# Order of the layers, the replication and the tanh in the last four feed-forward stages of a vision-transformer block

### Which function is being tuned?

```python
def _coupling_net(h, w1, b1, w2, b2, w3, b3, w4, b4):
    h = _gelu(h @ w1 + b1)          # 256 -> 256
    h = _gelu(h @ w2 + b2)          # 256 -> 128
    h = _gelu(h @ w3 + b3)          # 128 -> 64
    return jax.nn.sigmoid(h @ w4 + b4)   # 64 -> 1

def _twist(x):
    o_r, o_i, p_r, p_i = jnp.split(x, 4, axis=-1)
    return jnp.concatenate([p_r, -p_i, -o_r, o_i], axis=-1)

gf = _global_net(x.mean(axis=1, keepdims=True), ...)
out = x
for _ in range(3):
    tf = _coupling_net(out, ...)
    combined = 0.7 * gf + 0.3 * tf
    coupling = 0.1 + adaptive_range * (combined - 0.5) * 2.0
    out = out + coupling * _twist(out)
...
h = h + _ffn(_layernorm(h), ...)
```

### What was edited?

Stages 8 to 11 get loops of their own. On TensorE layer 4 is put directly behind layer 3 (before: behind the first half of the next stage's layer 2), and the replication of a stage is split by pair: its first half stands between the two halves of the next stage's layer 2, its second half behind the next stage's layer 3. On ScalarE the tanh is put behind the next stage's two first gelus of the first pair; both second-layer gelus come after the first-layer gelus of the second pair. Stages 0 to 7 call the two halves of the replication one after the other.

```diff
+        SHORT = 8
@@ ScalarE
-            for j in range(1, len(STAGES)):
+            for j in range(1, SHORT):
                 fill, end = LATER.get(j, ((), ()))
                 gelu3(*STAGES[j])
...
+            for j in range(SHORT, len(STAGES)):
+                gelu3(*STAGES[j])
+                if j + 1 < len(STAGES):
+                    gelu1(*STAGES[j + 1], 0)
+                tanh(*STAGES[j])
+                if j + 1 < len(STAGES):
+                    gelu1(*STAGES[j + 1], 1)
+                    gelu2(*STAGES[j + 1], 0)
+                    gelu2(*STAGES[j + 1], 1)
@@ TensorE
-            def replicate(i, cyc, G):
-
-                b, c = TB0[G], 2 * G
+            def replicate(i, cyc, G, e):
+
+                b, c = TB0[G], 2 * G + e
                 if cyc == 0:
                     pe.wait_ge(kap_ready[G], i * CYCLES + 1)
-                    spread(b[1], kap[:, G, 0, :], c)
-                    spread(b[2], kap[:, G, 0, :], c + 1)
+                    spread(b[1 + e], kap[:, G, 0, :], c)
                 elif cyc == 1:
                     pe.wait_ge(rs2_ready[G], 2 * i + 2)
-                    spread(b[1], rs2[:, G, 0, :], c)
-                    spread(b[2], rs2[:, G, 1, :], c)
-                    spread(b[0], rs2[:, G, 0, :], c + 1)
-                    pe.wait_ge(scaled[c], 4 * i + 3)
-                    spread(b[1], rs2[:, G, 1, :], c + 1)
+                    spread((b[1], b[0])[e], rs2[:, G, 0, :], c)
+                    if e:
+                        pe.wait_ge(scaled[2 * G], 4 * i + 3)
+                    spread((b[2], b[1])[e], rs2[:, G, 1, :], c)
@@
-            for j in range(1, len(STAGES)):
+            for j in range(1, SHORT):
...
-                replicate(*STAGES[j])
+                replicate(*STAGES[j], 0)
+                replicate(*STAGES[j], 1)
                 later(end)
+            for j in range(SHORT, len(STAGES)):
+                layer3(*STAGES[j])
+                if j > SHORT:
+                    replicate(*STAGES[j - 1], 1)
+                layer4(*STAGES[j])
+                if j + 1 < len(STAGES):
+                    layer2(*STAGES[j + 1], 0)
+                    replicate(*STAGES[j], 0)
+                    layer2(*STAGES[j + 1], 1)
```

More of the change, by code:

```diff
@@ L1857, in _ @@
             layer1_all(0, "b", 2)
-            replicate(0, 0, 0)
+            replicate(0, 0, 0, 0)
+            replicate(0, 0, 0, 1)
             layer2(0, 0, 1, 0)
```

### What did one profiled run look like?

How to read it: one execution, slowest core, us unless ns; L and a number is a source line. 1 busy time by engine, 2 the same in 40 slices (tenths; PEclk the granted TensorE clock), 3 DMA queues, 4 the chain that set the end, 5 groups by cost and what they waited for, 6 DMA issues and landing times.

```text
span 489.9 us, 11333 instructions; the slowest of 8 cores (485.4 to 489.9 us)
## 1 busy us (share of the span) xinstructions
PE 440.2 (90%) x4016; PEld 369.1 (75%) x4016; DVE 369.5 (75%) x923; ACT 325.1 (66%) x780; POOL 275.3 (56%) x426
## 2 busy tenths in 40 slices
PE   4988899999999999999999999998699889898750
PEld 4987789889898898898988877877588567575420
DVE  4766966979879779798797997687785587178784
ACT  1165778877877788788777887955645665556340
POOL 9456484775957858759668779563661000350042
PEclk9997999999999999999999897889889999999985
DMA  8434252453434524522323314333000000022003
GB/s 229 141 98 106 67 148 46 119 126 81 118 78 114 130 46 120 129 76 69 78 68 79 70 46 110 70 81 75 3 1 1 1 0 1 0 69 66 0 30 104
DMA packets 26721, 36.67 MB, mean 75 GB/s; under 512 B 2264, under 2 KB 22184, under 8 KB 26664
## 3 DMA queue, kind: packets, MB, share of 16 engines
q1 hardware_dynamic: 26664, 35.93, 29.2%
HBM read 11.13 MB, written 3.23 MB: 29 GB/s over the span
## 4 chain that ended last, share of the span: by engine, by line
PE 48%; DVE 22%; ACT 13%; POOL 7%; issue 6%; DMA 2%; SPq 0%; DVEq 0%; POOLq 0%; ACTq 0%
PE ps L1337 13%; PE ps L1747 8%; DVE mx L1028 6%; PE ps L1432 6%; PE ps L1393 5%; PE ps L1763 4%; ACT p L611 4%; DVE mx L1021 4%; DVE hn L956 4%; POOL qkv L511 2%; POOL p L495 2%; POOL qkv L509 2%; DMA w_tok<-in_w_tok 1%; ACT p L615 1%; ACT a L800 1%
## 5 line engine op out<-in xcount | busy, mean ns | idle before, releaser
L1337 PE MATMUL ps<-xb,w_tok 128*128 128x196 f32 x384 | 85.2, 356 | 2.2 <-DMA xb<-in_x 1.9
L596 POOL TENSOR_SCALAR h<-h,fin 128x256 f32<-128x256 f32 (+1 forms) x28 | 19.5, 710 | 90.4 <-DVE fin L1229 90.4
L1337 PEld LDWEIGHTS ps<-xb,w_tok 128*128 128x128 f32 x384 | 65.5, 200 | 2.8 <-issue 2.1
L1028 DVE TENSOR_REDUCE mx<-ps 69x2 f32<-69x396 f32 x128 | 64.7, 552 | 2.5 <-PE ps L1486 2.4
L611 ACT ACTIVATE p<-ps 128x394 f32<-128x394 f32 x128 | 57.5, 511 | 5.9 <-PE ps L1393 5.0
L495 POOL TENSOR_SCALAR_AFFINE_SELECT p<-p 128x512 f32<-128x512 f32 x64 | 43.7, 682 | 27.4 <-ACT p L611 27.4
L1021 DVE TENSOR_REDUCE mx<-ps 128x4 f32<-128x512 f32 x64 | 42.3, 680 | 22.2 <-PE ps L1479 22.2
L509 POOL TENSOR_TENSOR qkv<-qkv,early 128x256 f32<-128x256 f32 (+1 forms) x32 | 23.1, 722 | 59.1 <-DVE qkv L987 59.1
L1393 PE MATMUL ps<-qZ,kT 128*128 128x396 f32 (+1 forms) x256 | 50.9, 341 | 3.2 <-ACT mxT L604 1.2
L1393 PEld LDWEIGHTS ps<-qZ,kT 128*128 128x128 f32 (+1 forms) x256 | 41.8, 187 | 7.6 <-issue 2.4
L1763 PE MATMUL ps<-a,feed 128*128 128x394 f32 x96 | 37.5, 512 | 5.5 <-ACT a L800 5.5
(11 more groups left out here) (200 smaller groups left out, 1210.8 us busy)
## 6 DMA issues: line engine op xcount, KB each, us to landing
qZ<-qT SPq DMA_DIRECT2D x32, 396.0 KB, 5.1
xb<-in_x SPq DMA_DIRECT2D x16, 588.0 KB, 6.3
kZ<-kT SPq DMA_DIRECT2D x64, 128.0 KB, 2.6
out<-h SPq DMA_DIRECT2D x8, 256.0 KB
out<-h SPq DMA_DIRECT2D x8, 138.0 KB
qZ<-mxT SPq DMA_DIRECT2D x64, 3.1 KB
feed<-in_feed SPq DMA_DIRECT2D x1, 582.5 KB, 11.1
w_tok<-in_w_tok SPq DMA_DIRECT2D x1, 512.0 KB, 7.1
```

The costliest lines, as they stand in the source:

```text
L1028: v.tensor_reduce(mx[:T1, 1, 4 * i + c:4 * i + 4:2], ps[:T1, SBANK[3 * i + 1 + c], 0:2 * TE].rearrange("p (a b) -> p a b", b=TE), AX.X, AL ...
L1337: mm = t_.matmul(ps[:, W[ft], 0:NP], w_tok[:, k, ft * P:ft * P + P], xb[:, m % XB, k, :], start=k == 0, stop=k == KT - 1)
```

### How fast was the old version?

| what | value |
|---|---|
| time, median of 3 runs | 490.99 us (489.25 to 530.59) |
| the profiled execution | 491.64 us, span 489.9 us on its slowest core (485.4 to 489.9) |
| PE busy over the span | 440.2 us (90%) |
| DVE (VectorE) busy | 369.5 us (75%) |
| ACT (ScalarE) busy | 325.1 us (66%) |
| POOL (GpSimd) busy | 275.3 us (56%) |
| chain that ended last | PE 48%, DVE 22%, ACT 13%, POOL 7%, issue 6% |

### Did it help?

The kernel needs nearly the same time, 0.49% less.

The changed kernel took 489.18 us (median of 13 runs) against 491.84 us for the kernel before in as many runs; the ratio is 0.9951, interval [0.9941, 0.9962], so about 2.4 us are won.

What follows compares the result with a forecast made beforehand. VectorE was taken to bound the last stages: 4.0 us of tanh waits removed, less 2 x 0.75 us of new stalls, gives -2.5 us, from 490.99 to 488.5 us; range 486.3 to 490.8.

Steps and rivals of the forecast that it cites:

- VectorE's wait for tanh closes the loop and goes away (4.0 us): Last four stages: VectorE idles three times for tanh before its coefficients, 4.0 us in all; nearly all of it goes.
- Tanh is done about 1.5 us before it is asked for: ScalarE, last four stages: tanh ahead of the gelus finishes about 1.5 us early, so coefficients start once VectorE is free.
- The split brings a new stall of about 0.75 us in stages 8 and 9: VectorE waits about 0.8 us for the replication's second half behind layer 3; summed as 2 x 0.75 us.
- The gain reaches the end undiminished, as VectorE binds in the later stages too: After the replicating stages: VectorE still binds, so the whole -2.5 us reaches its final updates; the stores behind stay unchanged.
- 4.3 was added up: Replication start to VectorE's second pair: first half 0.75, layer 2 1.59, gelu 0.59, layer 3 0.88, transposes about 0.5 us.
- the last transposes with their hand-over: TensorE to VectorE, behind layer 3: four transposes of the replication's second half and their hand-over, about 0.5 us.
- 4.0, 1.5 and nothing: Sum's terms: 4.0 us of tanh waits removed, 2 x 0.75 us of new stalls, no loss in later stages.

### Why was the prediction right, and what it sized a little wrong?

The change was forecast at -2.5 us (488.5 us) with a range of 486.3 to 490.8; it measured 489.18 us, ratio 0.9951, about -2.4 us. The main cause: in the kernel before, VectorE stood idle 1.33, 1.36 and 1.36 us for the tanh of stages 8, 9 and 10, although nothing but the order of work on ScalarE and TensorE held it up; early tanh and early layer 4 together remove all of it, and a replication whose second half stands behind the next layer 3 makes VectorE wait 0.83 us in each of stages 8 and 9 and so gives some of it back. From the coefficients of stage 7 to those of stage 11 the kernel took 29.03 us before and 26.70 us after. The steps in turn:

- **VectorE's wait for tanh closes the loop and goes away (4.0 us).** Right. Stage by stage, the time from one stage's coefficients to the next went from 6.82 to 5.41, from 8.51 to 7.98 and from 8.51 to 7.97 us. Without an idle gap VectorE also starts its coefficients some 0.08 us before its last instruction has ended (460.31 against 459.34 + 1.05), so each removed wait is worth 1.41 to 1.44 us. The Trainium skill, "TensorE: Matmul & The Clock Gate", section "Architectural detail: the array is 16× 32×32, not 1× 128×128", calls ScalarE and VectorE strict first-in first-out. The trace agrees as to ScalarE: with tanh in its old place, and layer 4 early, layer 4 was done at 450.93 us and tanh started at 453.76, behind gelus that it has no need of, and VectorE still waited 4.0 us.
- **Tanh is done about 1.5 us before it is asked for.** Right, though it was stated without its terms: it was done 1.26 us ahead in stage 8 and 1.61 us in stages 9 and 10 (in stage 9 at 458.70, and VectorE came at 460.31). It takes both moves. With layer 4 early as the only move the kernel took as long as before (ratio 1.001 [0.9997, 1.0022]); with tanh early as the only move it was slower (1.0077 [1.0056, 1.0099]), as TensorE's clock fell on four of eight cores of its profiled execution, while the other four won 0.2 us in the stretch; with both, and the replication whole, it had the full gain (0.9952 [0.9936, 0.9969]). With tanh early, the replication split and only layer 4 late it had about half (0.998 [0.9969, 0.999]).
- **The split brings a new stall of about 0.75 us in stages 8 and 9.** Right in kind, and 0.83 us in size: VectorE could take stage 9's second pair 465.42 - 460.99 = 4.43 us from the replication's start where 4.3 was added up (which gives a stall of 0.8, of which the sum used 0.75); the term that was short is the last transposes with their hand-over, 465.42 - 464.76 = 0.66 us where 0.5 was put. With the overlap that VectorE loses there too, it is about 0.9 us per stage. With the second half of the replication ahead of layer 3 instead of behind it, the stall is gone and the kernel has a ratio of 0.9918 [0.9902, 0.9935], 1.83 us less in the stretch.
- **The gain reaches the end undiminished, as VectorE binds in the later stages too.** This held through stage 10 and failed by a little in stage 11, where VectorE binds no longer: layer 2, layer 3, gelu and layer 4 end the chain there, tanh is done at 473.59, VectorE has been free since 473.52, and stage 11's coefficients follow stage 10's after 5.34 instead of 5.19 us.

The sum by the measured terms: three removed waits, 1.41 + 1.44 + 1.44 = 4.29 us; two new stalls, 2 x 0.91 = 1.82; stage 11, 0.15; together -2.32 us, where 29.03 - 26.70 = 2.33. The forecast had 4.0, 1.5 and nothing: the waits were worth 0.29 us more, the stalls cost 0.32 us more and stage 11 another 0.15. So the total came within 0.2 us partly because these errors cancel, which is luck.

One thing the forecast never weighed is the clock. It stayed at 1.00 on all eight cores of the changed kernel as long as TensorE had work, while two neighbouring orders, with tanh late in the changed kernel and with tanh early in the old one, lost 1.6 us and 3.8 us to it (the first on all eight cores, the second on four). That the changed order was spared was luck as far as the forecast goes.

The forecast did not ask what the split is worth by itself. Putting the whole replication back behind layer 2 left the stretch at 26.71 us: the earlier first half gains what the later second half loses. The gain of this change is that of early tanh and early layer 4. The split pays in other company: with tanh early and layer 4 late the stretch is 27.93 us with it, and 28.85 us without it on the cores at full clock; and with both early and its second half ahead of layer 3 it is 24.88 us.

### What carries over to other kernels?

When two streams of work alternate over in-order engines, look for the engine whose idle time ends each round and ask what the awaited instruction stands behind rather than what it needs; then move every link of its path at once: here layer 4 moved alone won nothing, and tanh moved alone made the kernel slower. Each move puts something else behind the moved work: follow the other consumer (here the second pair) the same way and fill a gap in which the engine waits anyway, as TensorE's gap between layer 2 and layer 3. Compare such variants by a stretch between two fixed instructions: it repeated within 0.04 us over the cores of a run whose TensorE ran at full clock in it, where the spans of the cores of one run differed by up to 7 us. Look at the granted clock in that stretch before a difference is put down to a wait.

### What did the runs show of the hardware that was not expected?

Small moves of order changed TensorE's granted clock, and in one kernel that cost more than the move could win. With the split kept and tanh back in its old place, TensorE idled 2.37 us ahead of stage 8's replication, its granted clock fell from 1.00 to 0.50 (1.2 GHz of 2.4) for about 3 us, and layer 2 took 2.47 instead of 1.54 us; the stage was 1.6 us longer than that stall and the wait for tanh explain at full clock, on all eight cores. In the next stage TensorE idled 2.62 us, and the clock stayed at 1.00 on all eight: the length of the gap alone does not decide.

With tanh early and everything else as before, the clock fell on four of eight cores, on core 1 behind an idle gap of 1.20 us, with TensorE busy 1.37 of the 2 us ahead of it; those four had a stretch of 32.7 us where the other four, with the same order and gaps, had 28.85. The kernel before has one such core too: core 4 stood at 0.50 between 456 and 458 us and had a stretch of 29.86 instead of 29.03 us. In the changed kernel all eight cores had the same stretch within 0.02 us.

The Trainium skill, "TensorE: Matmul & The Clock Gate", section "What's actually happening", says that the clock is throttled by default and that activity releases it. The rows of the run with tanh late agree as to the release: the clock was back at 1.00 by 458 us, after TensorE had been busy without a gap since 454.69. What decides which gaps and which cores fall was not tried and stays open.

A smaller thing: of two VectorE instructions in a row the second started about 0.08 us before the first had ended (460.31 against 459.34 + 1.05), and each wait loses that too. So a removed wait was worth 1.41 to 1.44 us where its row gives 1.33 to 1.36.
